# Attention and mixture of experts: the f16 halves of two experts' weights formed by casting and adding DMAs

### What is the reference?

```python
# x: (2, 1024, 256); context: (2, 64, 256); 16 heads; 8 experts, the best 2 per token, hidden 704
x = x + attention(layernorm(x), ctx, ctx, abundance)          # 64 keys, log(abundance) added to the scores
xf = layernorm(x)
scores = softmax(xf @ gate_w.T)                               # 8 experts
sel = top_k(scores + expert_bias, 2)
for each expert e, for the rows routed to it (scaled by their score):
    h = silu(rows @ w1[e]) * (rows @ w3[e])                   # (256 x 704) each
    out += h @ w2[e]                                          # (704 x 256)
x = x + out
```

### What does the change do?

For experts 4 and 5 nothing is staged. In steps 4 to 11 GpSimd issues a DMA that reads a piece as f32 and writes it to `w_hi` as f16; a step later VectorE writes the negated high half into `w_lo`; a step after that GpSimd issues a second DMA that reads the same piece again and adds it onto `w_lo`. The other 24 pieces go as before, by a plan with fewer entries. TensorE also waits for the adding DMAs ahead of the expert tiles.

```diff
--- before.py
+++ after.py
@@ -233,7 +233,7 @@
             o_ps o_recip o_norm ot_ps ot_sb attn_ps x2_ready ln2_stats ln2_mv ln2_ve ln2_rstd ln2_shift xn2_ready
             x2t_ps x2t_sb logit_ps logit_sb whi wlo
             route exp_in exp_out silu_table scores_in selected prefix_ps oneh_ready slots_ps get_ready put_ready experts_ready
-            get_idx gat0 gat1 put_idx put_done sc_tmp sc_ready x16_hi x16_lo gt_in0 gt_in1 h_ps silu_done h_ready h16_hi h16_lo
+            cast0 cast1 negated added0 added1 get_idx gat0 gat1 put_idx put_done sc_tmp sc_ready x16_hi x16_lo gt_in0 gt_in1 h_ps silu_done h_ready h16_hi h16_lo
             ht_in0 ht_in1 g_first ends_hi ends_lo y_ps y_ready copied carried_dve carried_pool carried_sp""".split()
         s = {n: sem(n) for n in names}
         w_loads = [[s["w_loads00"], s["w_loads01"]], [s["w_loads10"], s["w_loads11"]]]
@@ -268,9 +268,10 @@
 
 
 
-        plan = [[], [], [0, 1], [0, 1], [0], [1, 0], [1, 1]] + [[0], [0, 1], [0], [1, 0], [1, 1]] + [[0]] + [[0, 1]] * 3 + [[]] * 4
+        plan = [[], [], [0, 1], [0, 1], [0], [1], [1]] + [[0], [0, 1], [], [1], [1]] + [[0], [0, 1], [0], []] + [[]] * 4
+        BY_DMA = (4, 5)
         late = [[]] * T + [[0, 0], [1, 1], [], []]
-        halves = [iter([(e, g) for e in range(E) for g in range(2)]) for _ in range(2)]
+        halves = [iter([(e, g) for e in range(E) if e not in BY_DMA for g in range(2)]) for _ in range(2)]
         placed = [0, 0]
         PIECES = []
 
@@ -287,7 +288,35 @@
         LATE = len(PIECES)
         late_step = [[add_piece(kind) for kind in kinds] for kinds in late]
         assert len(at_step) == len(late_step) == STEPS
-        assert len({p[:3] for p in PIECES}) == len(PIECES) == 4 * E and {p[0] for p in PIECES[LATE:]} == {E - 1}
+        assert len({p[:3] for p in PIECES}) == len(PIECES) == 4 * (E - len(BY_DMA)) and {p[0] for p in PIECES[LATE:]} == {E - 1}
+
+        cast_pieces = [(e, g, kind) for e in BY_DMA for g in range(2) for kind in range(2)]
+
+        def cast_column(n):
+
+            e, g, kind = cast_pieces[n]
+            return e * WE + g * HALF + kind * W13
+
+        def cast_load(pool, w, n, done, **how):
+
+            e, g, kind = cast_pieces[n]
+            at = cast_column(n)
+            if kind == 0:
+                pool.dma_start(w[:, at:at + W13].rearrange("p (k f) -> p k f", k=KD),
+                               (w1, w3)[g][e].rearrange("(k p) f -> p k f", p=P), **how).then_inc(done, 16)
+                return
+            c0 = g * KF // 2 * P
+            full = KF // 2 - g
+            pool.dma_start(w[:, at:at + full * D].rearrange("p (c d) -> p c d", c=full),
+                           w2[e][c0:c0 + full * P, :].rearrange("(c p) d -> p c d", p=P), **how).then_inc(done, 16)
+            for r in range(2 * g):
+                pool.dma_start(w[r * FL:(r + 1) * FL, at + full * D:at + W2H], w2[e][F - FL:F, :], **how).then_inc(done, 16)
+
+        def cast_landed(n):
+
+            return sum(48 if p[1:] == (1, 1) else 16 for p in cast_pieces[:n + 1] if cast_pieces.index(p) % 2 == n % 2)
+
+        FIRST_CAST = 4
 
         def rank(n):
 
@@ -548,6 +577,17 @@
                         .then_inc(s["ln2_shift"], 1)
                 if here(t, -5):
                     rows_apply(t + 5)
+                if 0 <= t - FIRST_CAST < len(cast_pieces):
+                    n = t - FIRST_CAST
+                    if n >= 2:
+                        pool.wait_ge(s[f"cast{n % 2}"], cast_landed(n - 2))
+                    cast_load(pool, w_hi, n, s[f"cast{n % 2}"])
+                if 0 <= t - FIRST_CAST - 2 < len(cast_pieces):
+                    n = t - FIRST_CAST - 2
+                    pool.wait_ge(s["negated"], n + 1)
+                    if n >= 2:
+                        pool.wait_ge(s[f"added{n % 2}"], cast_landed(n - 2))
+                    cast_load(pool, w_lo, n, s[f"added{n % 2}"], accum_op=ALU.add)
                 for n in at_step[t]:
                     piece_low(n)
                 if t == T:
@@ -1026,6 +1066,11 @@
                     queries_low(t + 3)
                 if t == 1:
                     tokens_low(5)
+                if 0 <= t - FIRST_CAST - 1 < len(cast_pieces):
+                    n = t - FIRST_CAST - 1
+                    cols = slice(cast_column(n), cast_column(n) + (W13, W2H)[n % 2])
+                    dve.wait_ge(s[f"cast{n % 2}"], cast_landed(n))
+                    dve.tensor_scalar(w_lo[:, cols], w_hi[:, cols], -1.0, None, ALU.mult).then_inc(s["negated"], 1)
                 if t == T + 3:
                     ranks(0, EARLY)
                 if here(t, 4):
@@ -1420,6 +1465,8 @@
             keep_clock(2)
             pe.wait_ge(s["experts_ready"], 1)
             pe.wait_ge(s["wlo"], len(PIECES))
+            for i in range(2):
+                pe.wait_ge(s[f"added{i}"], cast_landed(len(cast_pieces) - 2 + i))
 
             def step(j, par):
                 static = isinstance(j, int)
```

### What does the profiler show before the change?

The page is one execution under the profiler, slowest core; times in us unless marked ns, Lnnn a source line. Parts: engine busy times, 40 slices in busy tenths (PEclk is TensorE's granted clock), DMA queues, the critical chain, the costliest instruction groups (busy, mean ns, idle before and its releaser), DMA issues.

```text
span 402.0 us, 10071 instructions
## 1 busy us (share of the span) xinstructions
PE 360.4 (90%) x2681; PEld 267.9 (67%) x2682; DVE 238.5 (59%) x615; ACT 198.8 (49%) x346; POOL 237.5 (59%) x288
## 2 busy tenths in 40 slices
PE   2777999999999894989999999999999999999960
PEld 2556898988988542456676676766777677777750
DVE  1887775877675489265555655556555566555520
ACT  3577887897899420143333334333343343433320
POOL 7548986787689810423656566565665656656241
PEclk9896998999899998899999999999999999999997
DMA  7944978897995410248777778776787777989410
GB/s 231 350 64 119 254 216 204 240 217 203 215 297 175 144 21 2 67 93 123 127 144 134 128 129 144 140 136 114 131 145 139 135 128 128 148 139 129 90 22 0
DMA packets 119348, 57.92 MB, mean 144 GB/s; under 512 B 96050, under 2 KB 113980, under 8 KB 119324
## 3 DMA queue, kind: packets, MB, share of 16 engines
q1 hardware_dynamic: 111232, 47.73, 51.2%
q0 software_dynamic: 7488, 9.48, 15.9%
q10 hardware_dynamic: 604, 0.41, 0.4%
HBM read 26.78 MB, written 9.37 MB: 90 GB/s over the span
## 4 chain that ended last, share of the span: by engine, by line
PE 78%; DVE 8%; DMA 3%; issue 3%; ACT 3%; POOL 2%; POOLq 1%; SPq 0%; ACTq 0%; DVEq 0%
PE sc L1437 12%; PE sc L1439 11%; PE sc L1438 11%; PE bank L1317 7%; PE bank L1465 6%; PE bank L1462 6%; PE bank L1464 5%; PE ptps L1381 3%; PE bank L1367 3%; PE sc L1254 3%; PE bank L1332 2%; DMA w_hi<-n_L_xattn_in_proj_weight 2%; POOL w_lo L517 1%; DMA out<-xn,put_now 1%; PE sc L1285 1%
## 5 line engine op out<-in xcount | busy, mean ns | idle before, releaser
L608 POOL DMA_INDIRECT out<-xn,put_now x39 | 62.3, 1597 | 70.1 <-issue 48.3
L1437 PE MATMUL sc<-w_hi,arena 128*128 x312 | 97.7, 313 | 4.1 <-issue 2.1
L811 ACT ACTIVATE arena<-sc,slot_score 128x352 f32<-128x352 f32 x78 | 43.1, 553 | 112.8 <-PE sc L1439 111.7
L1438 PE MATMUL sc<-w_hi,arena 128*128 x312 | 97.5, 313 | 0.0
L1439 PE MATMUL sc<-w_lo,arena 128*128 x312 | 97.5, 313 | 0.0
L1146 DVE SCALAR_TENSOR_TENSOR arena<-sc,slot_score,arena 128x352 f32<-128x352 f32 x78 | 45.5, 584 | 82.7 <-ACT arena L811 82.7
L517 POOL TENSOR_TENSOR w_lo<-stage_w,w_hi 128x1408 f16<-128x1408 f32 (+1 forms) x32 | 71.9, 2256 | 13.2 <-ACT w_hi L636 12.3
L1462 PE MATMUL bank<-w_hi,arena 128*128 x234 | 63.8, 273 | 3.1 <-DVE xn L1159 1.8
L1465 PE MATMUL bank<-w_lo,arena 128*128 x234 | 61.7, 273 | 0.0
L1464 PE MATMUL bank<-w_hi,arena 128*128 x195 | 53.1, 273 | 0.0
L578 POOL DMA_INDIRECT arena<-table,get_now x32 | 35.0, 1094 | 25.6 <-POOL get_now L572 25.6
(11 more groups left out here) (199 smaller groups left out, 627.2 us busy)
## 6 DMA issues: line engine op xcount, KB each, us to landing
stage_w<-in_L_ffn_w SPq DMA_DIRECT2D x16, 704.0 KB, 5.0
stage_w<-in_L_ffn_w SPq DMA_DIRECT2D x8, 384.0 KB, 3.5
stage_w<-in_L_ffn_w SPq DMA_DIRECT2D x8, 256.0 KB, 4.3
out<-arena SPq DMA_DIRECT2D x16, 128.0 KB, 3.1
table<-xn SPq DMA_DIRECT2D x16, 128.0 KB, 2.9
arena<-in_x SPq DMA_DIRECT2D x2, 768.0 KB, 8.3
stage_w<-in_L_ffn_w SPq DMA_DIRECT2D x16, 64.0 KB, 4.1
arena<-arena SPq DMA_TRANSPOSE x52, 5.4
```

Of the source, the lines that this page charges most:

```text
L608: pool.indirect_dma_start(out=rows_out, out_offset=bass.IndirectOffsetOnAxis(ap=put_now[par][:, 0:1], axis=0), in_=y_sb[par], in_offset=No ...
L811: act.activation(sil[par].rearrange("p (c n) -> p c n", c=2)[:, c, :], h1_ps[:, c, :], ACT.Silu, scale=slot_score[par][:, 0:1]).then_inc(s ...
L1437: pe.matmul(ps[:, c, :], gT[par][:, k, :], w_hi[:, cols], start=k == 0, stop=False)
L1438: pe.matmul(ps[:, c, :], gT[par][:, KD + k, :], w_hi[:, cols], start=False, stop=False)
```

### How fast was the old version?

| what | before |
|---|---|
| time, median of 3 runs | 404.34 us (401.42 to 404.7) |
| the profiled execution: its time, its span | 403.74 us, 402.0 us |
| TensorE matmul busy | 360.4 us, 90% of the span |
| VectorE, ScalarE, GpSimd busy | 238.5, 198.8, 237.5 us |
| `w_hi` pieces on ScalarE (line 636) | 32, mean 1104 ns |
| `w_lo` pieces on GpSimd (line 517) | 32, mean 2256 ns |
| q0, the queue of software DMAs | 7488 packets, 9.48 MB |

### What was predicted before the run?

The prediction took TensorE to set the pace in the attention steps, every other engine having a little slack. From 404.3 us it took 4.5 off and gave 2.5 back: 402.3 us, range 397.5 to 410.

### Faster or slower?

The kernel now needs 3.4% more time.

| what | before | after |
|---|---|---|
| median of 10 runs | 404.13 us (401.42 to 407.19) | 420.9 us (414.38 to 428.8) |
| ratio to before | | 1.034 (95% interval 1.0276 to 1.0405) |
| the profiled execution: its time, its span | 403.74, 402.0 us | 413.18, 411.4 us |
| VectorE, ScalarE, GpSimd busy | 238.5, 198.8, 237.5 us | 249.8, 191.4, 240.1 us |
| q0, software DMAs: MB, share of 16 engines | 9.48, 15.9% | 13.94, 24.5% |

The change made the kernel slower by 3.4%. The ratio leaves out executions with a lower granted clock, which the median of 420.9 us holds and of which the new kernel has many, so it is less than the ratio of the medians.

What follows compares the result with a forecast made beforehand.

Steps and rivals of the forecast that it cites:

- The 4.5 us: Attention steps 55.08 to 69.62 and 82.00 to 102.93: excess of 2.16 and 2.36 us over normal steps, taken as won.
- an f16 negation that runs well above one column a cycle fits: VectorE, attention steps: fits 0.43 us idle ahead of the logits copy; otherwise a few tenths to a microsecond per step.
- The give-back of 2.5 us: Attention steps: about 2.5 us of the gain estimated lost again in waits, eight steps at 0.3 us.
- The issues of the software transfers: GpSimd: 24 added transfers at about 1.1 us each, some 26 us in place of 18.
- The rival that was named: Casting and adding transfers land 2 us later, VectorE delays eight residual adds about 1 us: 410 us; slower-by-over-1% chance 0.26.
- The clock that falls with the gaps: Part of the 410 us rival, attention steps: TensorE's clock falls with the gaps; no separate size given.
- The DMA engines were named as nearly full: Weights of two experts are read twice while the DMA engines are already 0.8 to 1.0 busy.

### Why was the prediction wrong?

The prediction was 402.3 us, within 397.5 to 410, with 0.26 for slower by over 1%. Measured: 420.9 us, ratio 1.034 (1.0276 to 1.0405).

The main cause of the loss: VectorE's f16 negation does not get done while GpSimd subtracts, and behind the issue of an adding DMA GpSimd subtracts until later in the step. In the changed kernel's trace six of the eight negations end 0.22 us (768 columns) or 0.39 to 0.40 us (1408 columns) after a GpSimd subtraction and take 0.83 to 3.89 us, while free ones take 0.35 and 0.52 us. Behind the negation in VectorE's queue stands the residual add, the attention's output added to the tokens, for which TensorE's next transposes wait. It comes late: TensorE waited for VectorE 5.8 us in all, 3.27 us of it at once. Behind the waits its granted clock fell to the lower level, and one step grew from 6.19 to 12.49 us, 3.27 us of it wait and about 3 us clock. With the adding transfers cut to narrow strips, the same time as with whole ones within the intervals, moving the negation from VectorE to ScalarE brought the ratio from 1.0312 to 1.0047. In the changed kernel itself the same move does not win the loss back: with the whole transfers kept the ratio rose to 1.0548, by the second cost below. The Trainium skill, "SBUF — State Buffer", section "Who interferes with whom", has the rule: VectorE's `tensor_scalar` in a two-port mode and GpSimd share a pair of ports, and the second one "fully blocks" until the first has finished; ScalarE waits for neither. The traces agree, with 3.89 us for an operation of 0.52 us, and no wait for ScalarE's, which took 1.37 us beside a subtraction of 3.49 us. In the records of that longest case the negation starts 0.02 us ahead of the subtraction and is still the one that waits, so the recorded starts do not tell which of the two goes first.

Point by point:

- The 4.5 us by which the steps with two pieces were longer than normal ones were taken as won. The place was read rightly, and most of it was the clock: in the kernel before, TensorE waited 0.41 us at each of the two places, and the granted clock fell to the lower level behind it. In the changed kernel the step at the first place still took 8.45 us, after 8.35 us before, since a wait of 0.59 us for the residual add had taken the place of the one for ScalarE. In the traces with the negation on ScalarE and with whole or narrow adding transfers that step took 6.19 us. As a gain the 4.5 us were over-sized. Without adding transfers and with the negation on ScalarE the kernel came out 2.7 us below the kernel before.
- The step that failed was that "an f16 negation that runs well above one column a cycle fits" into the 0.43 us of idle time ahead of the logits copy. It does run fast, 1408 columns in 0.52 us, where the f32 subtraction of 1024 columns out of PSUM takes 1.21 us on the same engine. But it waits for GpSimd's subtraction, up to 3.89 us in all. The operation was priced alone, and not beside the neighbour it runs with.
- The give-back of 2.5 us (eight steps at 0.3 us) was the term mis-sized, and with it the clock, which the sum put at nothing there. TensorE's waits for VectorE came to 5.8 us, and the granted clock from 80 to 100 us was 0.83, where it was 0.98 before. Even without the adding transfers, where the longest wait was 1.89 us, the longest step took 12.65 us, with the clock at the lower level for some 8 us.
- The issues of the software transfers were priced at 1.1 us each and put at nothing in the sum. A plain casting issue in the place of the adding one takes 0.73 to 0.83 us and an adding one 1.26 to 1.43 us. That time moves the end of GpSimd's subtraction, and so of the negation, in the longest step: 2.50 us for the negation with no second transfer, 3.27 us with a plain casting one, 3.89 us with an adding one, whole or narrow. Without the negation's wait the narrow adding transfers cost 1.1 points (1.0047 against 0.9933).
- The rival that was named, a late cast that holds back the residual add, had the right victim and the wrong culprit. The clock that falls with the gaps, which it named too, did come. In the profiled execution the cast landed in 5.9 us, and the negation started right behind the operation ahead of it.
- The DMA engines were named as nearly full, and no price was put on that. It is the second cost. The software queue's share of the span rose from 15.9% to 24.5%, 64 to 101 us of all 16 engines, while the other queue's fell from 51.2% of 402.0 us to 47.5% of 411.4 us, 206 to 195 us. Beside the VectorE negation the bytes do not show (1.034 whole, 1.0312 narrow); with the negation on ScalarE they cost 5.0 points (1.0548 whole, 1.0047 narrow), and in the one traced execution of that kernel TensorE waited for DMA transposes that landed late. The two costs do not add up. That the first slows the steps so that the second fits is a reading, and no run shows it by itself.

What stays open: whether the late transposes are what costs the other executions with the whole transfers and the negation on ScalarE, as the traced one took 431.2 us and the rest 423.93 to 428.74 us; and how much of the traffic's cost is the reading and writing back of an adding transfer and how much the second read of the weights. The trace gives shares of 24.5% for adding and 22.6% for plain casting transfers of the same size; plain casting ones were not tried with the negation on ScalarE.

### What carries over to other kernels?

Price a fast VectorE operation on SBUF beside the GpSimd operation that runs in the same stretch: its worst case is the rest of GpSimd's operation, and what stands behind it in VectorE's queue pays. Price a wait of TensorE with the clock behind it, which here cost about as much again as a wait of 3.27 us. A DMA that casts or adds is not free of an engine, since GpSimd issues it, and an adding issue costs more than a casting one. Where the DMA engines are as full as here (0.8 to 1.0 of a stage), give every added transfer a price in their time, and after removing one wait look for what it hid.

### What did the runs show of the hardware that was not expected?

- The issue time of an adding transfer goes with its rows and not its bytes: 1.41 to 1.43 us for the three blocks of 128 rows of a w2 half, whole or with 24 of 256 columns, and 1.26 to 1.29 us for two blocks. The subtraction behind it is recorded as longer, 3.47 or 3.48 us in place of 2.90 us, but its record begins some 0.6 us before the issue ends.
- A negation that a GpSimd subtraction holds up finishes a fixed time after it, 0.38 to 0.40 us for 1408 columns and 0.21 to 0.23 us for 768 columns in five kernels, wherever in the subtraction it was started.
- In the traced execution (431.2 us) of the kernel with whole adding transfers and the negation on ScalarE, after steps of 6.19 us, the DMA engines' busy share rose to 1.45 in a stage in which they moved 132 GB/s, less than the 210 GB/s that the kernel before moved in the same stage at 0.83.
